# The stage between two attentions unrolled with three chunks in flight, and values kept as rows of 256 floats

## The edit

- Values: DRAM holds 256 floats per row, heads innermost within a group of 4 (the weights' columns are put in that order on the host). A chunk's values leave in one DMA instead of four. The attention loads them with one DMA per group instead of four; the ones and zeros are written once on chip by GpSimd. In the value products the weights are now read with a stride of four floats.
- The attended rows are kept in DRAM per chunk, so a chunk is loaded with one DMA instead of four (also in after_attentions); a group's store writes pieces of 256 bytes.
- between_attentions is unrolled; while chunk c is finished, c+1 is in its second norm and c+2 in its projection. x1, n1, queries, keys, values and the statistics have two buffers. The first norm's scaling and the sum x1 move from VectorE to GpSimd, the copy of the values from VectorE to ScalarE.

```diff
+def heads_inside(a):
+    return a.reshape(-1, H // 4, 4, HD).swapaxes(-1, -2).reshape(a.shape)
...
-        "wv": w[2 * C:].T.reshape(CC, P, C).transpose(1, 0, 2),
-        "bv": np.tile(bias[2 * C:], (P, 1)),
+        "wv": heads_inside(w[2 * C:].T).reshape(CC, P, C).transpose(1, 0, 2),
+        "bv": np.tile(heads_inside(bias[2 * C:]), (P, 1)),
...
-        "wqkv2": chunks(f("w_qkv")), "wo2": chunks(f("w_o")), "wg": chunks(f("wg")),
+        "wqkv2": chunks(np.concatenate([qkv[:, :2 * C], heads_inside(qkv[:, 2 * C:])], 1)), "wo2": chunks(f("w_o")), "wg": chunks(f("wg")),
...
-    vt = t.sbuf("lp_v", [P, NT, H, 2 * HD])
...
                 sp.wait_ge(v_used, NT * (ck + 1))
-                for j in range(NT):
-                    kb = half * NT + j
-                    dst = vs[bass.ds(b * H, H), :, kb * 2 * HD:(kb + 1) * 2 * HD].rearrange("h p e -> p h e")
-                    sp.dma_start(dst, vt[:, j]).then_inc(v_left, 16)
+                sp.dma_start(vs[bass.ds(ck, 1)].rearrange("a j p n -> p (a j) n"), vt[:, :, :]).then_inc(v_left, 16)
...
-            nc.vector.memset(vt[:, :, :, HD + 1:], 0.0).then_inc(zeroed, 1)
-            nc.vector.memset(vt[:, :, :, HD:HD + 1], 1.0).then_inc(zeroed, 1)
...
-                    nc.vector.tensor_tensor(vt[:, j, :, 0:HD], ps_t[j // 2][:, (j % 2) * C:(j % 2 + 1) * C].rearrange("p (h d) -> p h d", h=H),
-                                            bv, ALU.add).then_inc(v_used, 1)
+                    nc.vector.tensor_tensor(vt[:, j, :], ps_t[j // 2][:, (j % 2) * C:(j % 2 + 1) * C], bv, ALU.add).then_inc(v_used, 1)
...
+    x1c = t.sbuf("mi_x1", [P, 2, NT, C])
+    n1c = t.sbuf("mi_n1", [P, 2, NT, C])
...
+    out = t.sbuf("mi_out", [P, 2, 4, 2, CH], F32R)
+    vt = t.sbuf("mi_v", [P, 2, NT, C])
...
+    out_left = [[t.sem(f"mi_out_left{r}{k}") for k in range(2)] for r in range(4)]
...
+            def load_o(c):
+                if c < chunks:
+                    if c >= 2:
+                        sp.wait_ge(turned, CC * (c - 1))
+                    sp.dma_start(oc[:, c % 2], os[c]).then_inc(o_in[c % 2], 16)
...
+            def store_x1(c):
+                if c < chunks:
+                    sp.wait_ge(x1_ready, c + 1)
+                    sp.dma_start(x1t[c], x1c[:, c % 2]).then_inc(x1_left[c % 2], 16)
+                    load_x(c + 2)
...
+            def store_n1(c):
+                if c < chunks:
+                    sp.wait_ge(n1_ready, NT * (c + 1))
+                    sp.dma_start(n1t[c], n1c[:, c % 2]).then_inc(n1_left[c % 2], 16)
...
+                for hl in range(2):
+                    dst = qk[w][hl][b * H + g * 8:b * H + g * 8 + 8, 0:HD, half * CH:(half + 1) * CH]
+                    sp.dma_start(dst, out[:, c % 2, r, hl, :].bitcast(F32)).then_inc(out_left[r][c % 2], 16)
...
+            for c in range(2):
+                load_o(c)
+                load_x(c)
+            load_o(2)
+            load_o(3)
+            store_x1(0)
+            load_o(4)
+            store_x1(1)
+            store_n1(0)
+            for c in range(chunks):
+                store_n1(c + 1)
+                store_qk(c, 0)
+                store_qk(c, 1)
+                store_x1(c + 2)
+                store_qk(c, 2)
+                store_qk(c, 3)
+                load_o(c + 5)
+                sp.wait_ge(v_used, 2 * (c + 1))
+                sp.dma_start(vs[c].rearrange("j p n -> p j n"), vt[:, c % 2]).then_inc(v_left[c % 2], 16)
...
+        @block.gpsimd
+        def _(pool):
+            for c in range(chunks):
+                k = c % 2
+                pool.wait_ge(rstd_ready[Y], c + 1)
+                if c > 0:
+                    pool.wait_ge(x1_ready, c)
                 for j in range(NT):
+                    nc.gpsimd.tensor_scalar(yn[:, j], y[:, j], mv[:, k, Y, j, 0:1], rstd[:, k, Y, j:j + 1], ALU.subtract, ALU.mult).then_inc(yn_ready, 1)
+                pool.wait_ge(x_in[k], 16 * (c // 2 + 1))
+                if c >= 2:
+                    pool.wait_ge(x1_left[k], 16 * (c // 2))
+                    pool.wait_ge(n1_ready, NT * (c - 1))
+                pool.wait_ge(yn_ready, NT * (c + 1))
+                nc.gpsimd.tensor_tensor(x1c[:, k], xc[:, k], yn[:, :, :], ALU.add).then_inc(x1_ready, 1)
...
         @block.vector
         def _(dve):
+            def variance(c, which, src):
+
+                k = c % 2
...
+            def invert(c, which):
+                k = c % 2
+                dve.wait_ge(std_ready[which], c + 1)
+                nc.vector.reciprocal(rstd[:, k, which, :], std[:, k, which, :]).then_inc(rstd_ready[which], 1)
...
+            def take_y(c):
+                if c > 0:
+                    dve.wait_ge(yn_ready, NT * c)
...
+                dve.wait_ge(y_used, 2 * (c + 1))
+                variance(c, Y, y)
+
+            def normalise_x1(c):
+
+                k = c % 2
+                dve.wait_ge(x1_ready, c + 1)
+                variance(c, X1, x1c[:, k])
+                invert(c, X1)
+                dve.wait_ge(rstd_ready[X1], c + 1)
+                if c >= 2:
+                    dve.wait_ge(n1_left[k], 16 * (c // 2))
+                    dve.wait_ge(n_turned, CC * (c - 1))
+                for j in range(NT):
+                    nc.vector.tensor_scalar(n1c[:, k, j], x1c[:, k, j], mv[:, k, X1, j, 0:1], rstd[:, k, X1, j:j + 1],
+                                            ALU.subtract, ALU.mult).then_inc(n1_ready, 1)
+
...
+            for c in range(2):
+                take_y(c)
+                invert(c, Y)
+            normalise_x1(0)
+            for c in range(chunks):
+                if c + 1 < chunks:
+                    normalise_x1(c + 1)
+                if c + 2 < chunks:
+                    take_y(c + 2)
+                low(c, 0)
+                if c + 2 < chunks:
+                    invert(c + 2, Y)
+                for r in range(1, 4):
+                    low(c, r)
...
+            def take_oT(c):
+                if c > 0:
+                    act.wait_ge(y_ready, 2 * c)
+                take_transposed(c, turned, oT, oT_ready)
+
...
+            take_oT(0)
+            take_oT(1)
+            deviation(0, Y)
+            take_oT(2)
+            deviation(1, Y)
+            deviation(0, X1)
+            for c in range(chunks):
+                if c > 0:
+                    act.wait_ge(v_ready, 2 * c)
+                take_transposed(c, n_turned, nT, nT_ready)
+                if c + 1 < chunks:
+                    deviation(c + 1, X1)
+                high(c, 0)
+                if c + 2 < chunks:
+                    deviation(c + 2, Y)
+                for r in range(1, 4):
+                    high(c, r)
+                if c + 3 < chunks:
+                    take_oT(c + 3)
+                if c >= 2:
+                    act.wait_ge(v_left[c % 2], 16 * (c // 2))
+                for k in range(2):
+                    act.wait_ge(v_ready, 2 * c + k + 1)
+                    nc.scalar.copy(vt[:, c % 2, 2 * k:2 * k + 2, :], ps_y[k][:, :].rearrange("p (j n) -> p j n", j=2)).then_inc(v_used, 1)
...
+            def turn_o(c):
+                pe.wait_ge(o_in[c % 2], 16 * (c // 2 + 1))
+                if c > 0:
+                    pe.wait_ge(oT_ready, CC * c)
+                if c >= 3:
+                    pe.wait_ge(nT_ready, CC * (c - 2))
...
+            def turn_n1(c):
+                pe.wait_ge(n1_ready, NT * (c + 1))
+                pe.wait_ge(oT_ready, CC * min(c + 3, chunks))
+                if c > 0:
+                    pe.wait_ge(nT_ready, CC * c)
...
+            def project(c):
+                pe.wait_ge(oT_ready, CC * (c + 1))
+                if c > 0:
+                    pe.wait_ge(y_used, 2 * c)
+                if c >= 3:
+                    pe.wait_ge(v_used, 2 * (c - 2))
...
+            def queries_and_keys(c):
+                pe.wait_ge(nT_ready, CC * (c + 1))
                 for r in range(4):
...
+            def values(c):
+                pe.wait_ge(y_used, 2 * min(c + 3, chunks))
+                if c > 0:
+                    pe.wait_ge(v_used, 2 * c)
...
+            turn_o(0)
+            project(0)
+            turn_o(1)
+            project(1)
+            turn_o(2)
+            for c in range(chunks):
+                turn_n1(c)
+                if c + 2 < chunks:
+                    project(c + 2)
+                queries_and_keys(c)
+                if c + 3 < chunks:
+                    turn_o(c + 3)
+                values(c)
...
 def after_attentions(nc, t, n1, os, cst, h, logits):
...
-                for hg in range(HG):
-                    sp.dma_start(oc[:, half, :, hg * 4 * HD:(hg + 1) * 4 * HD],
-                                 os[bass.ds(2 * (b * HG + hg) + half, 1)].rearrange("a p q d -> p (a q) d")).then_inc(o_in[half], 16)
+                sp.dma_start(oc[:, half], os[bass.ds(2 * b + half, 1)].rearrange("a p q d -> p (a q) d")).then_inc(o_in[half], 16)
...
-    vh = t.sbuf(f"{name}_v", [P, SETS, GROUP, KB, 2 * HD])
```

(184 more changed lines are left out.)

23 lines of the change are left out of this document (7 added, 16 removed).

## The program it belongs to

```python
x = x + layernorm(latent_attention(layernorm(x)))     # x1
n = layernorm(x)                                      # n1
q, k, v = split(n @ w_qkv)                            # 16 heads of 16
o = softmax(causal(q @ k.T) / 4) @ v
h = layernorm1(n + o @ w_o)
...                                                   # 2 of 8 experts, norm
x = x + layernorm(norm2(h + moe))
```

## Where the time went without the edit

| | us |
|---|---|
| median of 3 runs (2601.55 to 2613.63) | 2604.82 |
| the profiled execution, its time | 2604.01 |
| its span in the trace | 2602.2 |
| TensorE busy, VectorE busy, ScalarE busy, GpSimd busy | 2020.8, 1579.1, 1046.3, 335.0 |
| mi_: first projection starts / attention a2 begins (GpSimd's first memset) | 892.0 / 1167.70 |
| 850 to 1200 us: TensorE (turning n1) waits for VectorE's n1, in total | 77.1 |
| 850 to 1200 us: VectorE (the sum x1) waits for the DMA that stores x1, in total | 70.1 |
| 850 to 1200 us: GpSimd waits for the stage to end | 289.6 |
| 880 to 1160 us: share of the 16 DMA engines busy / GB/s | 56.3% / 147 |
| latent_projections, last chunk: SyncE issues four value stores from 301.44 on, for | 8.75 |
| value products (L1765) in both attentions, 3,072 matmuls: busy; mean of one | 327.3; 0.499 |
| weight loads of those, mean of one | 0.108 |

### Its profile

One profiled execution on the slowest core, in us unless ns is written; L12 is line 12 of the kernel. 1 busy time (PEld: TensorE's weight loads), 2 busy tenths in 40 slices (PEclk: granted clock), 3 DMA queues, 4 the chain that ended last, 5 costly groups with the idle time before them and its releaser, 6 DMA issues. The chain is left out here.

```text
span 2602.2 us, 44399 instructions
## 1 busy us (share of the span) xinstructions
PE 2020.8 (78%) x13288; PEld 1292.2 (50%) x13289; DVE 1579.1 (61%) x4585; ACT 1046.3 (40%) x2498; POOL 335.0 (13%) x425
## 2 busy tenths in 40 slices
PE   5888379999999675536999999978105999999900
PEld 3444145555555344424555555537104788878700
DVE  3888478888787143326888878816533444444479
ACT  0212026666666411101666666642123333333300
POOL 0000101111111000001111111110382000000072
PEclk9999769999999777775999999988557999999955
DMA  3666665555552246666455544215482111111172
GB/s 114 170 185 183 177 138 123 123 123 123 123 123 67 53 133 156 156 161 160 151 161 163 162 130 123 69 40 148 143 276 91 40 36 40 36 40 38 33 244 79
DMA packets 343383, 314.58 MB, mean 121 GB/s; under 512 B 192160, under 2 KB 286368, under 8 KB 341712
## 3 DMA queue, kind: packets, MB, share of 16 engines
q1 hardware_dynamic: 332880, 280.22, 40.1%
q0 software_dynamic: 8064, 26.42, 2.9%
q10 hardware_dynamic: 2304, 6.29, 1.1%
HBM read 192.04 MB, written 119.54 MB: 120 GB/s over the span
## 5 line engine op out<-in xcount | busy, mean ns | idle before, releaser
L1713 ACT ACTIVATE a_p<-a_st 128x512 f32<-128x512 f32 (+3 forms) x1536 | 679.4, 495 | 392.5 <-PE a_st L1748 378.2
L1748 PE MATMUL a_st<-a_q,a_k 98*128 98x512 f32 (+3 forms) x1536 | 528.0, 384 | 17.6 <-DMA a_q<-a_mrow 6.6
L1642 DVE CUSTOM_DVE_ANT_0 a_kept<-a_r,mask 128x128 f32<-128x128 f32 (+3 forms) x1024 | 455.3, 485 | 136.5 <-PE a_r L1730 133.5
L1730 PE MATMUL a_r<-a_k,a_q 96*128 96x512 f32 (+3 forms) x1536 | 455.2, 375 | 102.1 <-DMA a_k<-k_high 93.7
L1748 PEld LDWEIGHTS a_st<-a_q,a_k 98*128 98x128 f32 x1536 | 283.2, 190 | 249.5 <-ACT a_p L1713 188.3
L1730 PEld LDWEIGHTS a_r<-a_k,a_q 96*128 96x128 f32 x1536 | 292.4, 200 | 182.5 <-DMA a_k<-k_high 94.5
L1645 DVE TENSOR_REDUCE a_mx<-a_r 128x1 f32<-128x512 f32 x512 | 329.3, 685 | 82.4 <-PE a_r L1730 78.9
L1765 PE MATMUL a_o<-a_p,a_v 128*32 128x512 f32 (+3 forms) x3072 | 327.3, 499 | 0.0
L1624 POOL TENSOR_SCALAR_AFFINE_SELECT a_p<-a_p 128x512 f32<-128x512 f32 x256 | 162.3, 634 | 942.3 <-ACT a_p L1713 942.3
L1159 PE MATMUL ex_h<-ex_xh,w_high 128*128 128x128 f16 x1152 | 247.4, 226 | 0.1
L1159 PE MATMUL ex_h<-ex_xl,w_high 128*128 128x128 bf16 x1152 | 240.2, 220 | 0.0
(11 more groups left out here) (182 smaller groups left out, 2301.0 us busy)
## 6 DMA issues: line engine op xcount, KB each, us to landing
a_q<-q_high SPq DMA_DIRECT2D x240, 128.0 KB, 3.3
a_k<-k_high SPq DMA_DIRECT2D x240, 128.0 KB, 3.5
a_v<-v_rows SPq DMA_DIRECT2D x128, 128.0 KB, 4.8
sw<-w_dram SPq DMA_DIRECT2D x16, 1024.0 KB, 5.8
a_k<-k_low SPq DMA_DIRECT2D x120, 128.0 KB, 3.3
a_q<-q_low SPq DMA_DIRECT2D x120, 128.0 KB, 3.4
sorted_rows<-a_zeros POOLq DMA_DIRECT2D x8, 1152.0 KB, 6.2
ex_xc<-sorted_rows SPq DMA_DIRECT2D x72, 128.0 KB, 2.0
```

Source lines behind the costliest of these rows:

```text
L1642: nc.vector.tensor_tensor_reduce(kept[:, n % BANKS, 0:width], scores, mask[:, 512 - width:512], 1.0, 3 * MASKED, ALU.add, ALU.max, best).t ...
L1713: nc.scalar.activation(prob[:, h, u % KEPT, 0:width], ps_st[s % 3][:, 0:width], ACT.Exp, scale=scale / copies).then_inc(p_ready, 1)
L1730: return nc.tensor.matmul(ps[e][:, 0:width], part_of(0, g, h, 0, depth)[:, qt * P:(qt + 1) * P], part_of(1, g, h, 0, depth)[:, k0 * P:k0 * ...
L1748: nc.tensor.matmul(ps_st[s % 3][:, 0:width], part_of(1, g, h, 0, depth + 2)[:, j * P:(j + 1) * P], part_of(0, g, h, 0, depth + 2)[:, q0:q0 ...
```

## Timing with the edit

New time over old: 0.9659, so faster.

The changed kernel takes 2516.65 us (median of 4 runs, 2516.3 to 2523.32), the kernel before 2606.43 beside it: ratio 0.9659, 95% interval 0.9631 to 0.9688, about 89 us less. The profiled execution's span is 2514.7 us, against 2602.2.

What follows compares the result with a forecast made beforehand. The prediction took a chain between the attentions, not an engine, to bound the time. Its terms, 66 + 18 + 7 + 5 - 10 = 86 us less, gave 2519 us, range 2478 to 2560.

Steps and rivals of the forecast that it cites:

- the chain: Between the attentions, a chain rather than an engine bounds the time, about 30 us a chunk over eight chunks.
- 10 us of losses: Set against the gains: 5 us for a deeper fill, 5 us for strided weights and smaller pieces in the attentions.
- the pace: Between the attentions, projections at an estimated 20.5 us a chunk instead of about 30, saving 7 x 9.5 = 66 us.
- a shorter end of this stage: Between the attentions, last n1 to stage end: from 46 to about 28 us by new order and one issue, 18 saved.
- The wait that the prediction read as one of order and buffers: Between the attentions, TensorE waits for n1, sum x1 for the DMA emptying its only buffer; the change removes both waits.
- The small terms: Latent projections 7 us and single loads 5 us saved; deeper fill 5 us, strided weights and smaller pieces 5 us lost.
- The latent projections: They end some 7 us sooner, for the same saving of value-store issues.
- One load of attended rows instead of four: Single loads of attended rows save about 5 us at two stage starts.
- A deeper fill: Filling the deeper pipeline between the attentions costs 5 us.
- The attentions were to lose 5 us: In the attentions, strided weights and smaller pieces cost 5 us.
- The way to slower: Strided weight loads no longer hide behind value products: 3,072 loads, 40 ns each, cost 123 us, about 2640 us; slower 0.04.

## Looking back

### Why the prediction was right, and where its reasons were not

**The main cause.** The gain of some 89 us comes from the stage between the attentions. From its first turn on TensorE to the first instruction of the second attention it took 278.3 us before and 193.0 after: 85.3 of the 87.5 us between the two profiled executions. Two parts of the change carry it about equally. With the new layout of values and attended rows alone (old order, single buffers) the stage took 227.4 us and the kernel 2552 us; with the new order alone (its second buffers and GpSimd's share with it, on the old layout) 234.8 us and 2560 us; with both 193.0 and 2517. The ratios to the kernel before multiply: 0.9792 x 0.984 = 0.9635, measured 0.9659.

| stage, us | old layout | new layout |
|---|---|---|
| old order | 278.3 | 227.4 |
| new order | 234.8 | 193.0 |

**Direction and total were right; the chain was half of it.** The prediction said that a chain bounds the time and not an engine, and put 84 of its 96 us of gains (against 10 us of losses) down to the pace and a shorter end of this stage, by the new order and the second buffers. It counted the layout only as 0.5 MB a chunk, as some 7 to 9 us of issuing at the end of a stage, and as 5 us of loads at the start of two stages. That step failed. The layout alone takes 51 us off the stage. It replaces value stores in pieces of 128 bytes by rows of 1,024, and loads of attended rows in pieces of 256 by longer ones: 104,320 DMA packets in the stage become 26,752, for 42.0 MB and 37.8 MB, and the time for which the 16 DMA engines are busy falls from about 165 to about 116 us. The issuing counts in every chunk and not only in the last: the store of x1 that the single buffer waits for stands in SyncE's queue behind the value stores and the next loads. In a chunk from the middle of the stage these took 8.3 and 3.4 us to issue, and x1 lay there for 27 us before its store was issued; with the new layout alone they took 1.0 and 0.7 us, and x1 lay there for 18. The sum x1 then waited for that store 31.9 us in all instead of 70.1, and TensorE for n1 38.2 instead of 77.1, with the buffers still single. The wait that the prediction read as one of order and buffers was in good part one for what stood ahead in the queue.

The Trainium skill, "DMA: Bandwidth & Descriptors", Specifications, says that transfers below 512 bytes don't run at line rate. Over the whole stage the runs agree: with the new order it moved 175 GB/s with the old pieces and 192 GB/s with the new ones. At its end, where only stores were left, the rates were alike (164 and 160 GB/s), with the DMA engines busy for 68% and 50% of the time.

**Second buffers: not needed.** With one buffer again for all that is stored, the stage took 192.0 us against 193.0. The pace fell to 19.2 us a chunk, but the stores that had queued up at the end (38.2 us after the last value product) then took 15.3. The new order alone is enough against the wait for the store of x1: with one buffer the trace shows none. Whether second buffers pay where less is stored wasn't tried.

**The pace was mis-sized.** From one chunk to the next 20.5 us was predicted, saving 66 us; it is 16.3 (between the value products, a chunk's last work on TensorE), saving 94.5. The prediction held the pace above TensorE's own time because of the DMA and of GpSimd. But the buffers and queues take in what the DMA can't yet move, so the first chunks run at TensorE's pace: busy for 79 of the 80 us from 920 to 1000, at granted clock 1.00. Over the whole stage the granted clock was 0.85 instead of 0.73, and the same 512 matmuls were busy for 133.8 us instead of 159.8. Queries and keys are stored in two parts, high and low; with the low parts' stores left out the pace was 14.5 us, the 14 to 15 that the prediction gave TensorE alone at a higher clock. GpSimd's scalings and sum, 7.2 us a chunk, are hidden: with them on VectorE again the stage took 195.7 us.

**The end was wrong in sign.** The time from the last n1 to the end of the stage was to fall from 46 to 28 us; it rose to 66. The chunks now outrun their stores, and from 1045 to 1077 us nothing computes. Leaving out the stores of the low parts, 8.4 of 37.8 MB, cut the stage from 193.0 to 148.8 us, with 5.0 us left after the last value product: the stores set the end. Issuing four of a chunk's 13 DMAs from a second engine changed next to nothing (190.4 us). This is what the Trainium skill says in "DMA: Bandwidth & Descriptors", Issuing engines are not separate DMA queues: another issuer saves only the time of issuing.

**The small terms.** The latent projections were to end 7 us sooner: they ended 4.9 us sooner (at 308.7 instead of 313.6), and the first attention's row scores came 6.6 us sooner. One load of attended rows instead of four was to save 5 us at two starts: 2.0 and 1.6. A deeper fill was to cost 5 us: from the first turn to the first value product it cost 0.6. The attentions were to lose 5 us: they lost 3.2 and 7.3 (1.4 of it the two memsets that come first). The pace saved 28.5 us more than was predicted, and the end, counted from the last value product, cost 8.6 us instead of saving 18: two wrong terms that nearly cancel. That 2519 came so near to 2517 is luck.

**The way to slower** was that strided weight loads come into the open. They did get slower, from 0.108 to 0.147 us each, and 3,072 value products were busy for 338.0 us instead of 327.3, but their idle time stayed 0.0. With the old layout and the new order they were at 327.3 again. The loss is some 11 us, not 123. No row that it names showed the 40 ns that it took for each load; 39 were measured. The group after:

```profile
L1823 PE MATMUL a_o<-a_p,a_v 128*32 128x512 f32 (+3 forms) x3072 | 338.0, 513 | 0.0
...
L1823 PEld LDWEIGHTS a_o<-a_p,a_v 128*32 128x32 f32 x3072 | 83.5, 147 | 86.1 <-issue 60.5
```

**What stays open.** What limits the rate behind the queues isn't settled: the DMA engines are busy only 61% of the stage at 192 GB/s, and with one buffer 252 GB/s were reached for 40 us (955 to 995). Of the layout's 51 us the runs don't part the size of the pieces from the number of DMAs, nor the values from the attended rows, as all changed together. Whether unrolling matters apart from the order wasn't tried.

### To carry to other kernels

When a stage waits for a buffer that a DMA empties, look at what stands ahead of that DMA in its queue before you add a buffer: lighter neighbours can be worth as much as a deeper pipeline, and here a second buffer was worth nothing, as the stores set the end. Before you predict a faster pace, work out bytes over a rate that the kernel has already reached: 37.8 MB at the 182 to 187 GB/s of the latent projections before the change (130 to 260 us) gives an estimate of 202 to 208 us for this stage, which took 197 with its loads. That is a guide and no limit, as the 252 GB/s above show. And count the end of a stage from the last byte stored, not from the last instruction.

### What the runs showed of the hardware

- GpSimd's scaling of 128x256 took 1.22 us against VectorE's 0.41, its sum of 128x1024 2.35 us against 1.23: three times and nearly twice as long for the same work.
- Weight loads with a stride of four floats (16 bytes) took 0.147 us against 0.108.
- How long TensorE's clock stays low at the start of the first attention differs between executions of the same instructions. In the changed kernel it was 0.92 from 360 to 390 us; in the profiled execution with one buffer it was still 0.50 there (1.2 of 2.4 GHz); in both TensorE had waited some 40 us for loads, until 328 us, and been busy since. That attention then took 13.5 us longer (566.2 against 552.7), which is about the spread of that kernel's runs (2516 to 2532 us; one was profiled). The kernel without the stores of the low parts, with two buffers, shows the same 566.2 us and a granted clock of 0.51 there, so it has nothing to do with the buffers.
